# The first block of a fused transformer kernel folded into the attention block, with the FFN weight's rounding spread over three head pairs

**Profiler page.** The page is one execution under the profiler, slowest core; times in us unless marked ns, Lnnn a source line. Parts: engine busy times, 40 slices in busy tenths (PEclk is TensorE's granted clock), DMA queues, the critical chain, the costliest instruction groups (busy, mean ns, idle before and its releaser), DMA issues. The chain is left out here.

```text
span 2961.2 us, 58952 instructions; the slowest of 8 cores (2944.6 to 2961.2 us)
## 1 busy us (share of the span) xinstructions
PE 2654.5 (90%) x23920; PEld 1391.6 (47%) x23920; DVE 774.8 (26%) x1709; ACT 1688.7 (57%) x1884; POOL 223.8 (8%) x191
## 2 busy tenths in 40 slices
PE   0799967769999997899999979999998889999977
PEld 0467643345555554454444445555554444444433
DVE  3333354942222220320000042222221240000038
ACT  5321125649999999453043048999999653023034
POOL 1100002330000000000000000000000000000013
PEclk9999978989999999999999989999999999999989
DMA  9900011241111102055565531211102056556532
GB/s 222 72 2 2 2 30 57 91 74 23 27 23 23 30 13 30 1 70 74 77 80 72 78 41 30 32 26 27 23 13 37 1 121 118 76 73 83 73 78 107
DMA packets 170151, 157.69 MB, mean 53 GB/s; under 512 B 81440, under 2 KB 151328, under 8 KB 169760
## 3 DMA queue, kind: packets, MB, share of 16 engines
q0 software_dynamic: 144560, 92.28, 26.5%
q1 hardware_dynamic: 25328, 61.63, 6.8%
HBM read 214.71 MB, written 18.88 MB: 79 GB/s over the span
## 5 line engine op out<-in xcount | busy, mean ns | idle before, releaser
L1378 ACT ACTIVATE XTMPF<-cpsS_l,cNEGC 128x1024 bf16<-128x1024 f32 x1024 | 1043.2, 1141 | 4.9 <-PE cpsS_l L1337 3.5
L1526 PE MATMUL dpsF_l<-XNFM,WBUF 128*128 128x512 bf16 x2048 | 443.0, 379 | 7.8 <-DMA WBUF<-bw 4.3
L1321 PE MATMUL cpsV_l<-cVB_l,XTMPF 128*128 128x65 bf16 x8192 | 417.2, 195 | 1.7 <-ACT XTMPF L1378 1.7
L1321 PEld LDWEIGHTS cpsV_l<-cVB_l,XTMPF 128*128 128x128 bf16 x8192 | 301.0, 98 | 218.7 <-issue 218.7
L1272 PE MATMUL cpsp_l<-XNFM,WBUF 128*128 128x512 bf16 x1024 | 310.4, 384 | 16.1 <-DMA WBUF<-bwq 16.1
L1526 PEld LDWEIGHTS dpsF_l<-XNFM,WBUF 128*128 128x128 bf16 x2048 | 199.6, 98 | 250.3 <-issue 9.4
L1550 ACT ACTIVATE cJUNKF_l<-X 128x1024 bf16<-128x1024 f32 x32 | 33.8, 1057 | 410.5 <-DVE X L1576 410.5
L1576 DVE SCALAR_TENSOR_TENSOR X<-dpsF_l,X 128x512 f32<-128x512 f32 x64 | 44.3, 691 | 785.6 <-PE dpsF_l L1508 785.6
L1508 PE MATMUL dpsF_l<-WBUF,BIG 128*128 128x512 bf16 x1024 | 222.3, 379 | 0.0
L1508 PE MATMUL dpsF_l<-WBUF,cHID_l 128*128 128x512 bf16 x1024 | 222.3, 379 | 0.0
L1336 PE MATMUL cpsS_l<-cQAB_l,cKAB_l 64*128 64x512 bf16 x512 | 197.0, 385 | 18.9 <-ACT XTMPF L1378 18.6
(11 more groups left out here) (269 smaller groups left out, 2783.8 us busy)
## 6 DMA issues: line engine op xcount, KB each, us to landing
WBUF<-bw POOLq DMA_DIRECT2D x64, 1024.0 KB, 11.2
X<-x SPq DMA_DIRECT2D x4, 2048.0 KB, 18.6
spill<-X SPq DMA_DIRECT2D x16, 512.0 KB, 2.6
cKBA_l<-cKAB_l SPq DMA_DIRECT2D x32, 256.0 KB, 3.6
XTMPF<-spill SPq DMA_DIRECT2D x16, 512.0 KB, 5.1
y<-X SPq DMA_DIRECT2D x16, 512.0 KB, 2.6
XNFM<-fw SPq DMA_DIRECT2D x4, 1024.0 KB, 17.2
BIG<-wqkv POOLq DMA_DIRECT2D x16, 256.0 KB, 27.3
```

Source lines behind the costliest of these rows:

```text
L1321: m = t.matmul(psV[i // 4][:, (i % 4) * 65:(i % 4 + 1) * 65], ut(s)[:, i * 128:(i + 1) * 128], VB[h // 2 % 2][:, (h % 2) * 1040 + kb * 65: ...
L1378: sc.activation(out=ut(s), in_=psS[s % 2][:, :], func=AF.Exp, bias=CNEGC[:, c:c + 1], scale=0.125).then_inc(sem["exp"].h)
L1526: m = t.matmul(psF[k % 4][:, :], WBUF[:, o:o + 128], fm(c, half * 1024 + tg * 512, 512), start=(c == 0), stop=(c == NCH - 1))
```

**Timings so far.**

| | before |
|---|---|
| median of 3 runs (lowest to highest) | 2960.57 us (2955.81 to 2961.82) |
| the profiled execution | 2962.8 us; span of its slowest core 2961.2 us |
| TensorE busy | 2654.5 us (90%) |
| ScalarE busy | 1688.7 us (57%) |
| VectorE busy | 774.8 us (26%) |
| mean granted TensorE clock, die 0 / die 1 | 0.968 / 0.969 |

**Computes.**

```python
B, N, DIM = (8, 2048, 1024); H, M = (16, 64)
x = x + attn_a(_layernorm(x), w_qkv, w_proj)
x = x + ffn(_layernorm(x), weight, bias)
...                                  # attn_b (2 layers), then the same ffn again

def attn_a(x, w_qkv, w_proj):
    Q, K, V = heads(x @ w_qkv)       # 16 heads of 64
    Q = Q / 8; Q_l = mean of 64 groups of Q; K_l = the same of K
    kernel1 = softmax(Q @ K_l.T); kernel2 = softmax(Q_l @ K_l.T); kernel3 = softmax(Q_l @ K.T)
    return (kernel1 @ iterative_inv(kernel2) @ (kernel3 @ V)) @ w_proj   # 6 iterations

def ffn(x, weight, bias):
    amax = clip(max(abs(weight), axis=-1), 1e-8); w_scale = amax / 127
    w_q = clip(round(weight / w_scale), -128, 127)
    x_q, x_scale = the same for each token of x
    return (x_q @ w_q.T) * x_scale * w_scale.T + bias
```

**Modification.** The block p0 is gone. Its loads of x and constants stand at the head of pa's SyncE queue. VectorE takes the tile sums and ScalarE the sums of squares (16 passes each), then the layer norm's factors follow at once. The FFN weight is loaded chunk by chunk into the space of the inverse's matrices. The work on each of its 8 chunks is cut into three parts, and one part is put behind each of the 24 places of the first three head pairs at which VectorE copies out an odd Q/K projection or a group of values (8 places a pair). TensorE's transposes of a chunk stand in the same places, every third one. Each finished chunk is stored by itself, and the inverse waits for the stores. The Q, K and V weight loads of pairs 2 to 7 are each issued behind a certain eviction. Cut to its core:

```diff
...
     ROWS = sb("ROWS", [128, 32], F32, stA)
-    iK, iKT, iV, iVT, iAT = [sb("inv%d" % i, [128, 512], F32, stA) for i in range(5)]
+    INVB = sb("INVB", [128, 2560], F32, stA)
+    iK, iKT, iV, iVT, iAT = [INVB[:, i * 512:(i + 1) * 512] for i in range(5)]
...
-    def ln_act(s, ready=None):
...
-    FWS = tuple(sem["fw%d" % i] for i in range(4))
-    pst = ExitStack()
-    WQB = AE3
-    psW = [ps("psW%d" % i, [128, 1024], BF16, pst) for i in range(2)]
-    with nc.Block("p0") as block:
...
+    FWS = (sem["fw0"], sem["fw1"])
+    WQS = (sem["wqs0"], sem["wqs1"])
+
+    def wrow(c):
+
+        return INVB[:, (c % 2) * 1024:(c % 2 + 1) * 1024]
+
+    def load_fw(sp, c):
+        sp.dma_start(out=wrow(c), in_=fw[c * 128:(c + 1) * 128, :]).then_inc(FWS[c % 2].h, 16)
...
+    psB = psI[:, :].bitcast(BF16)
+    WQB = iAT.bitcast(BF16)
+
+    def wout(c):
+        return SOFT2[:, (c % 2) * 512:(c % 2 + 1) * 512].bitcast(BF16)
+
     with nc.Block("pa") as block:
+        @block.sync
+        def _(sp):
+            for q in range(4):
+                sp.dma_start(out=X[:, q * 4096:(q + 1) * 4096].rearrange("p (t d) -> p t d", t=4),
+                             in_=by_tile(x_in)[:, q * 4:(q + 1) * 4]).then_inc(XIN[q].h, 16)
+            for dst, src in ((IDB, c_idb), (CG, c_g), (IDF, c_idf), (CEYE, c_eye[:, 0:512]),
+                             (ONEF, c_onef), (ONEB, c_oneb)):
+                sp.dma_start(out=dst[:, :], in_=src).then_inc(sem["consts"].h, 16)
+            load_fw(sp, 0)
+            load_fw(sp, 1)
+            for c in range(NCH):
+                if c + 2 < NCH:
+                    sp.wait_ge(*sem["wq"].at(c + 1))
+                    load_fw(sp, c + 2)
+                sp.wait_ge(*sem["wqe"].at(c + 1))
+                sp.dma_start(out=by_chunk(wqs)[:, :, c * 128:(c + 1) * 128],
+                             in_=wout(c).rearrange("p (j n) -> p j n", j=NCH)).then_inc(WQS[c % 2].h, 16)
+            sp.dma_start(out=wss.rearrange("o (c p) -> p (o c)", p=128), in_=ROWS[:, 8:16],
+                         allow_slow_non_contiguous=True).then_inc(sem["wss"].h, 16)
+
...
         def _(g):
+            g.wait_ge(*XIN[3].dma(1))
+            load_qkv(g, 0)
+            load_qkv(g, 1)
+            g.wait_ge(*sem["ev"].at(1))
+            load_qkv(g, 2)
+            g.wait_ge(*sem["ev"].at(8))
+            load_qkv(g, 3)
             for p in range(4, NCH):
+                g.wait_ge(*sem["qa"].at((1, 3, 5, 7)[p - 4]))
...
+            wslots = {"n": 0}
+
+            def weight_turn():
+
+                n = wslots["n"]
+                wslots["n"] += 1
+                if n < 24 and n % 3 == 2:
+                    c = n // 3
+                    t.wait_ge(*sem["wq"].at(c + 1))
+                    if c:
+                        t.wait_ge(*sem["wqe"].at(c))
+                    for j in range(NCH):
+                        m = t.transpose(psB[:, j * 128:(j + 1) * 128], WQB[:, j * 128:(j + 1) * 128], IDB[:, :])
+                    m.then_inc(sem["wqt"].h)
...
                 if tt >= 2:
@@ -539,6 +511,8 @@
             for p in range(NCH):
                 for i in range(8):
                     qk(p, i)
+                    if i % 2:
+                        weight_turn()
...
+            s.wait_ge(*sem["czcol"].at(1))
+            ln_squares(s, SOFT2[:, :], lambda tt: XIN[tt // 4].dma(1))
+            ln_sqrt(s)
             for tt in range(NTT):
                 s.wait_ge(*sem["tr"].at(tt + 1))
                 s.activation(out=fm_tile(tt), in_=psT[tt % 2].rearrange("p (c n) -> p c n", c=NCH), func=AF.Copy
                              ).then_inc(sem["ev"].h)
             s.activation(out=XNL[0:64, :], in_=psLM, func=AF.Copy).then_inc(sem["xnl"].h)
-            s.wait_ge(*sem["wqs"].dma(2))
...
+            def weight_part():
+
+                n = wslots["n"]
+                wslots["n"] += 1
+                if n >= 24:
+                    return
+                c, w = n // 3, wrow(n // 3)
+                if n % 3 == 0:
+                    v.wait_ge(*FWS[c % 2].dma(c // 2 + 1))
+                    v.reduce_max(out=ROWS[:, c:c + 1], in_=w, axis=AX.X, apply_absolute_value=True)
+                    v.drain()
+                    v.tensor_scalar(out=ROWS[:, 8 + c:9 + c], in0=ROWS[:, c:c + 1], scalar1=1e-8, scalar2=1.0 / 127.0,
+                                    op0=ALU.max, op1=ALU.mult)
+                    v.drain()
+                    v.reciprocal(out=ROWS[:, 16 + c:17 + c], in_=ROWS[:, 8 + c:9 + c])
+                elif n % 3 == 1:
+                    v.drain()
+                    v.tensor_scalar(out=w, in0=w, scalar1=ROWS[:, 16 + c:17 + c], scalar2=MAGIC, op0=ALU.mult, op1=ALU.add)
+                    if c:
+                        v.wait_ge(*sem["wqt"].at(c))
+                    v.drain()
+                    v.tensor_scalar(out=WQB, in0=w, scalar1=-MAGIC, scalar2=None, op0=ALU.add, op1=ALU.bypass
+                                    ).then_inc(sem["wq"].h)
+                else:
+                    v.wait_ge(*sem["wqt"].at(c + 1))
+                    if c >= 2:
+                        v.wait_ge(*WQS[c % 2].dma(c // 2))
+                    v.tensor_copy(out=wout(c), in_=psB).then_inc(sem["wqe"].h)
...
                 st = max(k - 1, 0)
+                if k == 0:
+                    v.wait_ge(*WQS[0].dma(4))
+                elif st == 3:
+                    v.wait_ge(*WQS[1].dma(4))
...
+            v.memset(CZCOL[:, 0:1], 0.0)
+            v.memset(CZCOL[:, 1:2], EPS * 1024.0 * 1024.0).then_inc(sem["czcol"].h)
+            for tt in range(NTT):
+                if tt % 4 == 0:
+                    v.wait_ge(*XIN[tt // 4].dma(1))
+                v.reduce_sum(out=cols(SM_SUM + tt), in_=xrow(tt), axis=AX.X)
+            v.drain()
+            ln_dve(v)
+            v.wait_ge(*sem["lnv"].at(2))
             v.memset(VBUF[:, 64:1040:65], 1.0)
...
-            v.wait_ge(*sem["wqs"].dma(2))
             for p in range(NCH):
                 for i in range(8):
                     if i % 2:
                         qk_out(p, i)
+                        weight_part()
                     if p >= 3:
...
                     values_out(p, g)
+                    weight_part()
...
+                sp.wait_ge(*sem["wss"].dma(1))
...
```

More of the change, by code:

```diff
@@ L165, in build @@
     sem = {n: Sem(nc, es, n) for n in (
-        "x_in0", "x_in1", "x_in2", "x_in3", "fw0", "fw1", "fw2", "fw3", "consts", "czcol", "stat", "lnv", "xn", "tr", "ev", "xnl", "xlt", "wp0", "wp1", "wp2", "wp3", "wp4", "wp5", "wp6", "wp7", "qa", "qd",
+        "x_in0", "x_in1", "x_in2", "x_in3", "fw0", "fw1", "consts", "czcol", "stat", "lnv", "xn", "tr", "ev", "xnl", "xlt", "wp0", "wp1", "wp2", "wp3", "wp4", "wp5", "wp6", "wp7", "qa", "qd",
         "wa", "wb", "wc", "wd", "we", "wf", "qk", "qke", "ql", "qle", "vp", "vev", "ones", "smp", "mx", "negc",
@@ L169, in build @@
         "inv_pe", "inv_dve", "inv_act", "z2", "sv", "svn", "svb", "lm", "lme", "sx", "sxe", "mm", "res",
-        "wq", "wqt", "wqe", "wqs", "wql", "wsl", "fbd", "xf", "am", "r1", "bb", "sc", "spl0", "spl1", "spl2", "spl3", "z", "evs",
+        "wq", "wqt", "wqe", "wqs0", "wqs1", "wss", "wql", "wsl", "fbd", "xf", "am", "r1", "bb", "sc", "spl0", "spl1", "spl2", "spl3", "z", "evs",
         "par", "bv", "swp", "sc_s", "exp", "pv", "pvc", "pvt", "pvn", "wo", "h", "hg", "w2", "spa", "rda",
@@ L190, in ln_sqrt, with ln_dve @@
                      bias=CZCOL[:, 1:2]).then_inc(sem["stat"].h)
-    def ln_act(s, ready=None):
[L193 to L211, removed]
+    def ln_dve(v):
+        n = NTT
         st = sem["stat"]
@@ L229, in ln_dve, with ln_close @@
                                op0=ALU.mult, op1=ALU.mult).then_inc(lnv.h)
-    def ln_close(have_sums):
-        close(stat=(NTT if have_sums else 2 * NTT) + 1, lnv=2)
+    def ln_close():
+        close(stat=NTT + 1, lnv=2)
     def ln_apply(v, tt, out):
@@ L317, in build @@
-    pst.close()
-    ln_close(False)
+    FWS = (sem["fw0"], sem["fw1"])
[4 more added lines that the diff above has]
+        sp.dma_start(out=wrow(c), in_=fw[c * 128:(c + 1) * 128, :]).then_inc(FWS[c % 2].h, 16)
     def four(ap):
@@ L508, in inverse @@
                     t.wait_ge(*sem["inv_dve"].at(st + 1))
+                else:
+                    t.wait_ge(*sem["wqe"].at(NCH))
                 part, j = inv_kind(st)
@@ L527, in inverse @@
                 m.then_inc(sem["inv_pe"].h)
+            t.wait_ge(*sem["consts"].dma(6))
             for tt in range(NTT):
@@ L785, in build @@
     pst.close()
+    ln_close()
     close(xn=16, tr=16, ev=16, xnl=1, xlt=2, qk=64, qa=32, qd=32, vp=32, vev=32, negc=8, sx=32, sxe=32, sv=32, svn=32,
@@ L851, in _ @@
                 v.wait_ge(*sem["res"].at(33))
-                ln_dve(v, True)
+                ln_dve(v)
         pst.close()
         wsem.base += 16
-        ln_close(True)
+        ln_close()
         close(tr=NTT, ev=NTT, mm=32, res=33)
```

**Forecast.** The start was taken as bound by VectorE rounding eight FFN weight chunks ahead of the layer-norm factors, a chain TensorE hardly takes part in. Sum: 2960.6 - 43.5 + 5 + 4 = about 2926 us, range 2913 to 2940.

**Effect.** New time over old: 0.9874, so faster.

The changed kernel took 2923.32 us (median of 3 runs, 2921.83 to 2923.45) against 2960.57 us. The ratio is 0.9874, with a 95% interval of 0.9857 to 0.9892: 37 us faster, inside the range of 2913 to 2940 us.

What follows compares the result with a forecast made beforehand.

Steps and rivals of the forecast that it cites:

- the transposing stage: From first apply to first projection: left as it is at 34 us, giving the loads for pair 0 time to land.
- the turns: TensorE, first three pairs: eight groups of eight transposes, 0.61 us each at the high clock, 5 us given back.
- the forecast of 4 us: Groups of values: VectorE must also evict, take maxima and do the part; 1 to 2 us stall in each of three pairs.
- The step that failed: Between two odd projections TensorE works for over 3 us, so VectorE's parts of about 0.7 to 1.7 us hide there.
- The strongest rival: VectorE's in-order queue holds TensorE at all 24 places, 1.8 us each, 43 us; about 2966 us; slower overall had 0.03.
- the first term: Ahead of the layer norm: factors wait only for the sums, first apply near 37.5 instead of 81.08 us, 43.5 us earlier.

Runs made afterwards that it cites:

- the kernel with one turn of eight: The changed kernel with seven of TensorE's eight groups of transposes left out, each store writing the first chunk's transposed weights again; 2923.5 us (two executions).

**Why the prediction was right.**

**The main cause.** The gain is the chain of eight weight roundings that stood ahead of the layer norm's factors on VectorE. With the factors first, the first apply moved from 81.5 to 37.9 us (mean of the eight cores), 43.6 us. With all else of the change kept and the 24 parts of the rounding put back into one row ahead of the factors, the kernel took 2956.3 us, against 2923.3 us changed and 2960.6 us before. The prediction had 43.5 us for this term, from the time of the last load, four sums of 1.21 us and 2 us for the factors. On the slowest core the last load of x was seen 1.6 us later than assumed (31.57 against 29.93 us), and the factors took just the 2 us.

**What was missed on the gaining side.** The prediction left the transposing stage, from the first apply to the first projection, "as it is", at 34 us. It fell to 22.2 us. Putting one kind of wait into the kernel before, so that the Q, K and V weight loads of pairs 4 to 7 are issued behind ScalarE's evictions instead of at the head of the stage, brought it from 34.1 to 23.8 us by itself. This took away 5862 packets of about 250 bytes (on the slowest core) and, in the mean of the cores, 7.5 us in which TensorE halted with no releaser named and 1.3 us of waiting for ScalarE; the matmuls behind the halt had also run slower (eight transposes took 1.03 us, before it 0.61). The remaining 1.6 us of the stage were not taken apart. By all that the traces show the halt is a late load of TensorE's instructions: on all eight cores it stood at the same transpose and ended 1.3 to 3.3 us after an instruction packet of 16384 bytes had ended, at 104.6 to 113.0 us; with the weight loads out of the way that packet ended by 99.7 us on six cores, which had no such halt. The Trainium skill's page "Runtime: NRT & Kernel Launch", section "Instruction fetch mechanics", says that an engine's instructions are refilled by DMA in 16 KiB blocks and that the cost is mostly hidden. The size of the packet agrees, and here the cost was not hidden.

**What was mis-sized on the paying side.** The prediction had 9 us for the three pairs of heads that carry the rounding: 5 us for the turns (TensorE's eight groups of eight transposes) and 4 us of stalls, all at the groups of values. They took 14.3 us more (100.6 against 86.3 us). The waits of TensorE, in the mean of the eight cores, and the rows of the slowest one take this apart:

- At the groups of values TensorE waited 3.5 us where it had not waited before, in each pair once (0.8, 1.6 and 1.1 us on the slowest core). This is the forecast of 4 us, at the places that were named.
- The turns take 4.4 us from their start to the next matmul. Leaving seven of them out won 3.0 us, since waits for VectorE grew in their place.
- At the landmark scores TensorE waited 9.3 us instead of 5.9, 3.4 us that the prediction did not have.
- Some 3 us are left, by difference. They are work at the lower clock, also not in the prediction.

The step that failed is that a part put behind an odd Q/K projection hides, because another projection of over 3 us follows. The last odd projection of a pair is followed not by another, but by the landmark scores, which VectorE evicts behind the part. In pair 0 that part is the one with the maximum, in pair 2 the rounding, 1.6 us more of waiting each; in pair 1 it is a copy, which cost 0.15 us of waiting. The place in pair 0, first in the kernel before:

```profile
131.00 0.40 PE L443 MATMUL psM<-QK,KLB 64*64 64x128 bf16 x2 [0.96 <-DVE KLB L662]
...
131.56 1.96 PE L420 MATMUL psq<-WBUF,XNFM 128*128 128x128 bf16 x32
```

and in the changed kernel:

```profile
75.56 0.63 PE L402 MATMUL psM<-XNLF,BIG 128*128 128x64 bf16 x16
75.83 0.69 DVE L656 TENSOR_SCALAR QK<-psq 128x512 bf16<-128x512 f32 x1 [2.61 <-PE psq L376]
76.44 1.21 DVE L629 TENSOR_REDUCE ROWS<-INVB 128x1 f32<-128x1024 f32 x1
77.72 0.15 DVE L631 TENSOR_SCALAR ROWS<-ROWS 128x1 f32<-128x1 f32 x1
77.95 0.16 DVE L634 RECIPROCAL ROWS<-ROWS 128x1 f32<-128x1 f32 x1
78.05 0.22 DVE L668 TENSOR_SCALAR QLB<-psM 128x64 bf16<-128x64 f32 x1
78.19 0.21 DVE L670 CAST KLB<-psM 128x64 bf16<-128x64 f32 x1
78.77 0.40 PE L412 MATMUL psM<-QK,KLB 64*64 64x128 bf16 x2 [2.58 <-DVE KLB L670]
...
79.33 3.43 PE L389 MATMUL psq<-WBUF,XNFM 128*128 128x128 bf16 x32
```

TensorE's scores are done at 76.2 us, VectorE takes them at 78.05, and the wait of 2.58 us had been 0.96 us before. The next 32 matmuls then take 3.43 us where they took 1.96. The stretches of that core around it show why (columns: stretch, its length, busy us and instructions of TensorE, its weight loads, VectorE, ScalarE and GpSimd, then the granted clock, DMA share, GB/s). The first row is of the kernel before, behind the wait; the others are of the changed kernel:

```profile
131.50:135.40 3.90, 3.90 (x68) 3.73 (x66) 1.58 (x5) 0.00 (x0) 0.00 (x0) 1.00 0.01 4
...
64.70:75.50 10.80, 10.80 (x60) 5.14 (x57) 5.80 (x10) 1.79 (x3) 4.54 (x6) 1.00 1.06 129
75.50:79.30 3.80, 1.22 (x22) 0.67 (x19) 2.43 (x6) 0.00 (x0) 0.00 (x0) 0.97 1.31 132
79.30:81.30 2.00, 2.00 (x21) 1.97 (x20) 0.42 (x1) 0.00 (x0) 0.00 (x0) 0.50 1.52 170
```

After the wait the granted clock is 0.50, the lower level of 1.2 GHz, where the kernel before kept 1.00 in the same groups. The wait cost 1.6 us more than before and the clock behind it 1.5 us more; the prediction had priced only waits.

**What was not seen.** The store of the 1024 scales was issued at 79.6 us in the kernel before, ahead of the first apply, and stands at the start of pair 3 now (163.1 us). It holds 4 KB, but as 1024 elements of 4 bytes. Without it pair 3, the fourth pair, takes 37.5 us on every core instead of 41.5 in the mean. The queue's share of the sixteen transfer engines does not explain this: it rose to 33 to 38% on three cores but only to 7.0% on the other five, which have the longest pairs (43.9 and 43.2 us) among them. Instructions did come more slowly: a packet of 8192 bytes took 1.6 to 3.8 us with the store and 0.35 to 0.55 us without. How the store brings this about stays open. The Trainium skill's page "DMA: Bandwidth & Descriptors", section "Rules for kernel authors", says that a non-contiguous last dimension becomes one descriptor per element; the packet counts agree, 2080 in about 24 us with the store and 1040 without.

**The strongest rival** had VectorE hold TensorE at all 24 places, 1.8 us each, for 43 us (with the turns its terms add up to 2965 us, not the 2966 given). It held it for over half a microsecond at five (0.8 to 1.6 us longer than before), at two landmark scores and three groups of values, and the three pairs took 14.3 us more with turns and clock counted in. At the other places the work hid as forecast.

**The sum.** Forecast: 43.5 - 5 - 4 = 34.5 us. Measured: 43.6 + 11.9 - 14.3 - 4.0 - 0.8 = 36.4 us. The time was right, and the first term and the stalls at the groups of values for their reasons. That the total came so close is luck: the stage left as it was gave 11.9 us, the three pairs cost 5.3 us more than forecast and pair 3 another 4.0, and these errors nearly cancel. Had the loads not been gated, the forecast would by estimate have been about 8 us too good (36.4 - 10.3 = 26.1 against 34.5).

**What to carry to other kernels.**

Work that TensorE does not need yet is worth moving only from in front of a chain to under it, and the places must be chosen by what the filled engine has to do next: directly ahead of an eviction that TensorE waits for at once, a part of 1.6 us cost its length and, in one case, nearly as much again by the clock behind it. Before calling a neighbouring stage unchanged, list what the diff does to the transfers in flight in it, since many small packets lengthened a stage whose engines don't wait for that data, by making TensorE's instructions late. When an engine halts with no releaser named, look in the trace for the instruction packet that ended just before it went on. A store of single elements can cost a later stage far more than its bytes; a contiguous store is worth trying, though no run here tried it.

**What the runs showed of the hardware that was not expected.**

A store of 4 KB in 4-byte elements lengthened a compute stage by 0.6 to 6.4 us from core to core (38.1 to 43.9 us against 37.5), and in the kernel with one turn of eight by 0 to 10.9 us (37.5 to 48.4). It did so through halts of TensorE without a releaser on some cores and through a late copy on VectorE on others, on five cores after the store's own packets were over; on every core an instruction packet of 8192 bytes took 1.6 to 3.8 us where it took 0.35 to 0.55 without the store. Twelve weight loads of 256 KB in packets of some 250 bytes, for later pairs, lengthened the transposing stage by 10.3 us: TensorE stood for 4.2 to 12.9 us at one and the same transpose until an instruction packet of 16384 bytes had ended. The part of the kernel behind the attention, equal in all kernels, takes 2573.7 to 2594.3 us by core and execution, which is more than most of the effects measured here.
